# First graph layer: source scores by two one-hot products instead of a gather, and messages scattered from a ring of four groups onto four copies

### What does this kernel compute?

```python
def _L0_gnn_ref(x, edge_index, W_w, W_b, a_w, a_b):
    h = x @ W_w + W_b
    row, col = (edge_index[0], edge_index[1])      # source, destination
    a_src, a_dst = (a_w[:DIM], a_w[DIM:])
    e = h[row] @ a_src + h[col] @ a_dst + a_b
    e = jax.nn.leaky_relu(e, negative_slope=0.01)
    attention = jax.nn.softmax(e, axis=0)          # over all edges
    msg = attention * h[col]
    return jax.ops.segment_sum(msg, row, num_segments=N_NODES)
...
h = jnp.maximum(_layernorm(x, axis=-1), 0.0)
x = x + _L0_gnn_ref(h, edge_index, L0_gnn_W_w, L0_gnn_W_b, L0_gnn_a_w, L0_gnn_a_b)
...
```

### What does the change do?

The shifted-out and masked digits of each source number (low 7 bits, and the rest, below 49) are stored in DRAM beside the step's other rows at setup. `edge_weights` loads the destinations, the low digits and the high digits of 8 steps at a time, broadcast to all partitions (64 for the high digits), and makes the turned one-hots directly by a comparison with the partition's number, without TensorE. A product of the 128x68 table of source scores (column = high digit) with the low-digit one-hot gives each edge its 49 candidates in as many PSUM rows; a second product puts the destination score of the group's four blocks in rows 64 to 67; `mask` keeps the row of the high digit, and row 64+u for step u; a product with ones adds the rows up. The counts come from ScalarE's accumulated output of a copy. The duplicates are now found in `add_messages`, where `EQ` is made anyway, and the scatter's indices go into their own ring of four buffers. GpSimd waits, before each pair of scatters, until the scatters of the group before into the same two copies have landed. The zeroes are written while `edge_weights` runs, and 4 copies are zeroed, read back and added. Lines taken out of the functions printed above are left out here.

```diff
 BIG = 1.0e30
-COPIES = 8
+COPIES = 4
 TRASH = ROWS
...
@@ -249,13 +262,14 @@
                     mid = step_dst_d[1:ALL + 1, :]
                     for k, d in ((0, step_src_d), (1, mid), (3, step_first_d), (4, step_last_d)):
                         sp.dma_start(d.rearrange("(c p) e -> p c e", p=P), stepr[:, :, k, :]).then_inc(stored.h, 16)
-                    sp.dma_start(step_place_d.rearrange("(c p) e -> p c e", p=P), far).then_inc(stored.h, 16)
+                    for d, row in ((step_place_d, far), (step_lo_d, lo), (step_hi_d, hi)):
+                        sp.dma_start(d.rearrange("(c p) e -> p c e", p=P), row).then_inc(stored.h, 16)
                     sp.dma_start(step_dst_d[0:1, :], W[0:1, 0:P]).then_inc(stored.h, 16)
                     sp.dma_start(step_dst_d[ALL + 1:ALL + 2, :], W[0:1, 0:P]).then_inc(stored.h, 16)
-                    sp.wait_ge(stored.h, 16 * 8)
+                    sp.wait_ge(stored.h, 16 * 10)
                     for k, d in enumerate((step_place_d, step_first_d)):
                         sp.dma_start(quads_d[:, k * GROUP * P:(k + 1) * GROUP * P], d.rearrange("(q u) e -> q (u e)", u=GROUP)).then_inc(stored.h, 16)
-                    sp.wait_ge(stored.h, 16 * 10)
+                    sp.wait_ge(stored.h, 16 * 12)
                     sp.wait_ge(loaded.h, 16 * 6)
...
                     dve.wait_ge(rows_here[0].h, 16 * CHUNKS)
+                    V.tensor_copy(pcol64[0:64, :], pcol[0:64, :])
+                    V.tensor_scalar(pcol64[64:P, :], pcol[64:P, :], -64.0, None, ALU.add)
+                    c.link(V.tensor_copy(src_i, stepr[:, :, 0]))
+                    V.tensor_single_scalar(lo_i, src_i, P - 1, ALU.bitwise_and)
+                    c.link(V.tensor_single_scalar(hi_i, src_i, 7, ALU.arith_shift_right))
+                    V.tensor_copy(lo, lo_i)
+                    V.tensor_copy(hi, hi_i)
...
@@ -471,148 +492,193 @@
+        S2 = W[:, 5 * DIM:5 * DIM + 68]
+        zeros = T1[:, ROWS:ROWS + ROWS + P]
         def edge_weights():
...
             w = LG[:, 0:STEPS]
...
             tcols = LG[:, 2 * ALL:2 * ALL + BLOCKS]
...
+            wide = GROUP * P
+            halves = lambda k: [T2[:, (2 * k + h) * 2 * wide:(2 * k + h + 1) * 2 * wide] for h in range(2)]
+            PL, LO, HI = (halves(k) for k in range(3))
+            OT = [T2[:, 6144 + r * wide:6144 + (r + 1) * wide] for r in range(RING)]
+            LH = [T2[:, 8192 + i * wide:8192 + (i + 1) * wide] for i in range(2)]
+            M = [T2[0:68, 9216 + i * wide:9216 + (i + 1) * wide] for i in range(2)]
+            junk = [T2[:, 10240 + i * wide:10240 + (i + 1) * wide] for i in range(2)]
+            cs = [T2[:, 11264 + i * GROUP:11264 + (i + 1) * GROUP] for i in range(2)]
+            tables = T2[:, 11272:11272 + 3 * BLOCKS]
             counts = [cnt] + [tables[:, k * BLOCKS:(k + 1) * BLOCKS] for k in range(3)]
...
+            TT = [W[:, (6 + i) * DIM:(6 + i) * DIM + 68] for i in range(2)]
+            of = lambda buf, r: buf[r // 2][:, r % 2 * wide:(r % 2 + 1) * wide]
+            groups = STEPS // GROUP
+            trips = groups // RING
             with nc.Block() as block:
                 @block.gpsimd
                 def _(gp):
...
+                    gp.wait_ge(vv_done.h, vv_done.at(1))
+                    for k in range(COPIES):
+                        gp.dma_start(added_d[k].rearrange("(t p) f -> p t f", p=P),
+                                     zeros.rearrange("p (t f) -> p t f", f=DIM)).then_inc(scattered[k].h, 16)
                 @block.sync
                 def _(sp):
...
+                    def steps(m, h):
+                        for d, to in ((step_place_d, PL[h]), (step_lo_d, LO[h]), (step_hi_d, HI[h][0:64])):
+                            row = d[bass.ds(m * TURN, TURN), :].rearrange("(a s) e -> a (s e)", a=1)
+                            sp.dma_start(to, row.to_broadcast([to.shape[0], 2 * wide])).then_inc(steps_in[h].h, 16)
+                    def saved_before(j, r):
+                        k, times = (r - 1, j + 1) if r else (RING - 1, j)
+                        sp.wait_ge(hots_saved[k].h, hots_saved[k].at(16 * times))
+                        sp.sem_inc(hots_free.h, 1)
+                    def trip(j, first):
+                        for r in range(RING):
+                            n = j * RING + r
+                            sp.wait_ge(hots_made.h, hots_made.done(n))
+                            sp.dma_start(onehot_t_d[:, bass.ds(n * wide, wide)], OT[r]).then_inc(hots_saved[r].h, 16)
+                            if r or not first:
+                                saved_before(j, r)
+                            if r % 2:
+                                sp.wait_ge(masked.h, masked.done(n))
+                                steps(j * 2 + (2 + r // 2), r // 2)
+                    hots_free.lead(sp)
+                    steps(0, 0)
+                    steps(1, 1)
+                    trip(0, True)
+                    with sp.Fori(1, trips) as j:
+                        trip(j, False)
+                    saved_before(trips, 0)
+                    for h in range(2):
+                        sp.wait_ge(steps_in[h].h, steps_in[h].at(48 * (trips + 1)))
                 @block.tensor
                 def _(pe):
...
+                    scored.lead(pe)
+                    summed.lead(pe)
+                    def score(n, r):
+                        i = r % 2
+                        pe.wait_ge(hots_made.h, hots_made.done(n))
+                        pe.wait_ge(laid.h, laid.done(n))
+                        pe.wait_ge(masked.h, masked.done(n - 2))
+                        T_.matmul(bank(i)[0:68], S2, LH[i], start=True, stop=False)
+                        T_.matmul(bank(i)[0:68], TT[i], OT[r], start=False, stop=True).then_inc(scored.h, 1)
+                    def total(n, i):
+                        pe.wait_ge(masked.h, masked.done(n))
+                        pe.wait_ge(taken.h, taken.done(n - 2))
+                        for u in range(GROUP):
+                            last = T_.matmul(bank(2 + i)[:, u:u + 1], part(M[i], u), ones[0:68, 0:1], start=True, stop=True)
+                        last.then_inc(summed.h, 1)
+                    score(0, 0)
+                    with pe.Fori(0, trips) as j:
+                        for r in range(RING):
+                            n = j * RING + r
+                            score(n + 1, (r + 1) % RING)
+                            total(n, r % 2)
                 @block.scalar
                 def _(act):
...
+                    for s in (laid, taken, counted):
+                        s.lead(act)
+                    def lay(n, i, bs):
+                        act.wait_ge(scored.h, scored.done(n - 2))
+                        for u in range(GROUP):
+                            last = S_.activation(TT[i][:, 64 + u:65 + u], tcols[:, bass.ds(bs[u], 1)], ACT.Copy)
+                        last.then_inc(laid.h, 1)
+                    def count(n, i, r):
+                        act.wait_ge(hots_made.h, hots_made.done(n))
+                        act.wait_ge(count_added.h, count_added.done(n - 2))
+                        for u in range(GROUP):
+                            last = S_.activation(part(junk[i], u), part(OT[r], u), ACT.Copy, accum_out=cs[i][:, u:u + 1])
+                        last.then_inc(counted.h, 1)
+                    def take(n, i):
+                        act.wait_ge(summed.h, summed.done(n))
+                        S_.activation(w[:, bass.ds(n * GROUP, GROUP)], bank(2 + i)[:, 0:GROUP], ACT.Copy).then_inc(taken.h, 1)
+                    first = numbers_at(act, brow, 0, 2 * GROUP, BLOCKS)
+                    lay(0, 0, first[0:GROUP])
+                    lay(1, 1, first[GROUP:])
+                    count(0, 0, 0)
+                    with act.Fori(0, trips) as j:
+                        for r in range(RING):
+                            n = j * RING + r
+                            if r % 2 == 0:
+                                bs = numbers_at(act, brow, j * (RING * GROUP) + (r + 2) * GROUP, 2 * GROUP, BLOCKS)
+                            lay(n + 2, r % 2, bs[r % 2 * GROUP:r % 2 * GROUP + GROUP])
+                            count(n + 1, 1 - r % 2, (r + 1) % RING)
+                            take(n, r % 2)
                 @block.vector
                 def _(dve):
                     c = vch.on(dve)
+                    V.memset(zeros, 0.0).then_inc(vv_done.h, 1)
                     V.memset(cnt[:, :], 0.0)
+                    for h in range(2):
+                        for u in range(GROUP):
+                            V.memset(split(HI[h][64:68])[:, u::GROUP], float(u))
                     c.link(V.memset(tables, 0.0))
...
+                    for s in (hots_made, masked, count_added):
+                        s.lead(dve)
+                    def hots(n, j, r):
+                        i = r % 2
+                        dve.wait_ge(steps_in[r // 2].h, steps_in[r // 2].at(48 * j + 48))
```

(220 more changed lines are left out.)

169 lines of the change are left out of this document (13 added, 156 removed).

### What did one profiled run look like?

How to read it: one execution, slowest core, us unless ns; L and a number is a source line. 1 busy time by engine, 2 the same in 40 slices (tenths; PEclk the granted TensorE clock), 3 DMA queues, 4 the chain that set the end, 5 groups by cost and what they waited for, 6 DMA issues and landing times. The chain is left out here.

```text
span 14086.6 us, 184979 instructions
## 1 busy us (share of the span) xinstructions
PE 8075.6 (57%) x40719; PEld 6798.1 (48%) x40720; DVE 7354.0 (52%) x14767; ACT 2267.7 (16%) x6094; POOL 7605.0 (54%) x7819
## 2 busy tenths in 40 slices
PE   3777344442455546666364455556477757775776
PEld 3666344342444435555243455545355545554555
DVE  4555211113333327888788555566555555555555
ACT  0000000000111120000000000034233323332332
POOL 2777577774566507776000377700266646664665
PEclk6555566665566678888787666666788888888898
DMA  2222555555222216666343244433143433443433
GB/s 73 86 86 87 140 98 95 97 96 117 64 63 64 54 20 196 200 201 194 79 135 104 73 130 131 132 90 90 61 134 131 133 103 130 133 131 102 133 131 123
DMA packets 925604, 1563.65 MB, mean 111 GB/s; under 512 B 325712, under 2 KB 498300, under 8 KB 885232
## 3 DMA queue, kind: packets, MB, share of 16 engines
q1 hardware_dynamic: 534336, 925.36, 21.2%
q0 software_dynamic: 330160, 471.02, 15.5%
q10 hardware_dynamic: 61056, 166.75, 3.0%
HBM read 1228.10 MB, written 335.30 MB: 111 GB/s over the span
## 5 line engine op out<-in xcount | busy, mean ns | idle before, releaser
L1448 POOL DMA_INDIRECT T<-gather_d,srci x2508 | 2558.3, 1020 | 2264.3 <-PEq L70 1096.2
L1077 PE MATMUL PS<-T 128*128 x3392 | 1147.0, 431 | 1022.7 <-DMA T<-gather_d,slot_idx 468.3
L740 POOL DMA_INDIRECT added_d<-T,slot_idx x840 | 1306.7, 1556 | 364.3 <-issue 191.7
L839 DVE TENSOR_TENSOR T<-T,PS 128x128 f32 (+1 forms) x2940 | 769.3, 287 | 1362.7 <-remote 745.4
L1077 PEld LDWEIGHTS PS<-T 128*128 128x128 f32 x3392 | 779.8, 262 | 1210.5 <-issue 1149.7
L1252 PE MATMUL PS<-T 128*128 128x260 f32 (+1 forms) x3360 | 866.5, 420 | 522.8 <-DVE T L1301 318.6
L1492 PE MATMUL PS<-T,W 128*128 128x512 f32 x1248 | 815.7, 741 | 585.6 <-ACT T L1528 339.3
L1039 POOL DMA_INDIRECT T<-wide_d,slot_idx x848 | 942.8, 1112 | 380.3 <-issue 266.6
L1078 PE MATMUL PS<-T,ident 128*128 128x256 f32 (+1 forms) x3392 | 1086.1, 413 | 0.0
L512 POOL DMA_INDIRECT T<-score_d,slot_idx x848 | 856.9, 1010 | 374.1 <-issue 303.7
L1039 POOL DMA_INDIRECT T<-gather_d,slot_idx x848 | 845.6, 997 | 373.8 <-issue 362.5
(11 more groups left out here) (251 smaller groups left out, 16025.4 us busy)
## 6 DMA issues: line engine op xcount, KB each, us to landing
T<-quads_d SPq DMA_DIRECT2D x315, 1024.0 KB
T<-onehot_t_d SPq DMA_DIRECT2D x634, 256.0 KB
edge_rows_d<-T ACTq DMA_DIRECT2D x212, 512.0 KB
T<-step_src_d SPq DMA_DIRECT2D x422, 256.0 KB
T<-edge_rows_d SPq DMA_DIRECT2D x210, 512.0 KB
onehot_t_d<-T SPq DMA_DIRECT2D x212, 256.0 KB
edge_rows_d<-T ACTq DMA_DIRECT2D x212, 256.0 KB
T<-edge_rows_d SPq DMA_DIRECT2D x210, 256.0 KB
```

Source lines behind the costliest of these rows:

```text
L740: gp.indirect_dma_start(added_d[k][:, :], bass.IndirectOffsetOnAxis(ap=slot_idx[:, k:k + 1], axis=0), quad(OUT8, g)[:, u * P:(u + 1) * P], ...
L1077: T_.matmul(spot(g, u), part(quad(OT8, g), u), T2[:, bass.ds(bs[4 * g + u] * width, width)], start=True, stop=False)
L1448: gp.indirect_dma_start(part(R[n % RING], u), None, gather_d[:, :], bass.IndirectOffsetOnAxis(ap=srci[:, k:k + 1], axis=0)).then_inc(rows_ ...
```

### How long did it take before?

| what | value |
|---|---|
| time, median of 3 | 14080.44 us (14071.99 to 14122.59) |
| the profiled execution: its time, its span | 14088.39 us, 14086.6 us |
| first instruction of the loop of `edge_weights` on GpSimd | 228.28 us |
| last gather starts | 1515.4 us |
| first and last message scatter start | 1629.6 and 3354.7 us |
| store of the source scores issued (L803), VectorE goes on | 202.45 us, 227.78 us |
| zeroes for the 8 copies: first issue (L730) | 1542.36 us |
| copies read back and added (L762, L769) | 3363.45 to 3461.1 us |
| DMA share and rate, 1660 to 3360 us | 0.57, 94 GB/s |
| busy VectorE, 215 to 1530 us | 739.63 us of 1315 us |

### What did the forecast say?

GpSimd bound the old edge-weight stage, a single broadcast load the new one. Edge weights -200, store -25, scatters -75, zero fill -45, copies -44, setup +10 give -379 us: 13,700 us, range 13,560 to 13,860.

### Faster or slower?

The kernel now needs 3.8% less time.

The changed kernel takes 13561.85 us, median of 8 runs (13548.0 to 13569.73), beside 14097.25 us for the kernel before in as many runs (14064.07 to 14125.89). The ratio is 0.9621, with a 95% interval of 0.9608 to 0.9633: 3.8% faster, about 535 us. The forecast was 13,700 us with a range of 13,560 to 13,860; the time lies 2 us inside its lower edge.

A forecast was written before the change was run, and what follows sets the result against it.

The forecast's parts named there:

- Edge weights: First layer's edge-weight stage: GpSimd's gathers and index copies go, so about 1,290 us becomes about 1,090, 200 less.
- What paces the new stage: New edge-weight stage: one broadcast load of 1.25 MB under way at a time, 10 to 11 us for two groups.
- Scatters: Scatter stage: without the index copy but with two gates, 8.2 us a group becomes 7.85, 75 us less over 210 groups.
- the gates: Scatter stage: two waits for landings of scatters issued 3.7 us earlier; short waits remain, as one landed after 4.2 us.
- Zeroes: Between softmax and scatters: the zero fill leaves, 70 us less, of which perhaps 25 come back as slower loads at the start.
- Copies: After the scatters: four copies fewer to read back and add, at 11 us each, 44 us less.
- Store and setup: Ahead of the edge weights: the score store with 25 us of waiting goes, setup grows by about 10 us.
- The way to the other side: Scatter landings take 8 us, a group 11 us, adding 580 us; loads give nothing: about 14,600 us; slower by over 0.5%: 0.04.

### Why was the prediction right, and where its sizes were off?

The change made the kernel 3.8% faster, about 535 us, because GpSimd set the pace of both long stages of the first layer and lost work in both. The profiled span is 517 us shorter, and 511 us of that lie in the first layer: 205 us in the edge weights, 162 us in the scatters, 84 us between softmax and the first scatter, 44 us in reading the copies back, and 16 us ahead of the edge weights. The mechanism was the forecast one, but the saving was forecast at 379 us, so that the time lay only 2 us inside the range: the scatters gave 87 us more than their term, and the move of the zero fill 39 us more, 25 us of which is only that the forecast booked a slower start there.

**Edge weights, forecast -200 us, measured -205 us.** The claim was that the old stage was as long as GpSimd's 848 gathers with their index copies. That is shown: with the gathers put back beside the new products, into a buffer that nobody reads, the products were finished at 1,372 us while GpSimd gathered until 1,592 us, at 6.2 us a group of four, the first layer ended 299 us later, and the ratio to the kernel before rose from 0.9621 to 0.9793.

**What paces the new stage, forecast a load of which only one can be under way, 10 to 11 us for two groups; measured 9.7 us in a cycle and 10.3 us over the stage.** It takes 7.4 us from the issue of the 1.25 MB until VectorE goes on, where 8 to 9 us were forecast, and 2.3 us from there to the next issue, as forecast; VectorE waits 504 us in all for the loads. With the destinations and low digits loaded two groups earlier the stretch fell from 1,090 to 814 us at the same bytes, DMA went from 193 to 258 GB/s, and the first layer ended 267 us earlier (the kernel's ratio went from 0.9621 to 0.9374, on another chip). So the change left some 270 us lying in the order of its loads. The zero fill's 238 GB/s, taken as the rate of the load, was near enough; the sum came out right since transfer, landing and VectorE's part add up in a cycle with nothing else in it. That the stage's 1,090 us came out almost exactly has some luck in it: the cycle was shorter than forecast, and a slow start, which the forecast had booked elsewhere (below), made up for it.

**Scatters, forecast -75 us, measured -162 us: this term was mis-sized, by a factor of two.** The forecast was 7.85 us for a group of four scatters, the old 8.2 less the index copy (GpSimd's copy of the group's four indices into a small buffer, and its wait on it), but with two gates (waits, ahead of each pair of scatters, for the landings of the group before), and with short waits remaining. Measured are 7.52 us, which four scatters of 1.575 us and four gaps of 0.30 us fill. So the step that was mis-sized is the gates, some 0.3 us a group in the forecast and nothing measurable in the trace, 69 us over 208 groups: of the gaps ahead of scatters, the 171 that the profile puts down to a landing are 0.30 us on average (52.1 us in all) and the 659 others 0.31 us. With the index copy put back a group took 8.28 us, so the copy with its wait costs 0.76 us, 158 us over 208 groups, and is the cause of the term; the runs without it on the same chip took 7.53 and 7.56 us a group. Two groups fewer (208 for 210, since trips are counted otherwise) are a further 16 us that I had not seen in the diff; the two are 12 us more than the 162 us, since the group with the copy back was 0.06 us longer than in the kernel before. The Trainium skill, page "DMA: Bandwidth & Descriptors", section "Rules for kernel authors", says that an accumulating DMA's read and write are not held together, so that another accumulate on the same bytes in between is lost, and that one has to wait for the earlier one's semaphore. That is why the gates are there; no run here left them out, so the rule is not tested; the trace shows only that the gates cost nothing measurable with four copies.

**Zeroes, forecast -70 us with 25 us coming back; measured -84 us.** The stretch of softmax and what follows until the first scatter fell from 107.7 to 23.7 us. What comes back lies within the edge weights: in the first 100 us VectorE makes 15 groups' one-hots, and 20 in each later 100 us, part of which is the start itself; five groups at 5 us are the 25 us. I did not isolate it. The forecast booked them here, but they are in the 205 us above.

**Copies, forecast -44 us, measured -44 us**, at 11 us from one copy to the next before and after. **Store and setup, forecast -15 us, measured -16 us**: the wait of 25 us on the score store is gone, setup is 5 us longer and clearing buffers takes the rest.

**The way to the other side** was that each pair of scatters would wait 8 us for landings and a group take 11 us. It didn't come: a copy is used again 7.5 us after it was used last, and each landing was there within the 0.30 us that stands between any two scatters anyway, on average.

What stays open is what gathers without copies would be worth. With indices straight from the source table GpSimd made a group in 5.6 us, but every other engine slowed to one group in 33.6 us at a DMA share of 0.10, and the kernel took 14544.23 us, 1.03 of the kernel before. With the copies put back into the same written-out program it fell to 13852.8 us. So the copies are not pure loss in the gathers; by what path the gathers hold the others up, the runs don't tell. They tell where: ScalarE took up TensorE's results 18 to 19 us after they were ready and VectorE 7 to 8 us after, while their own instructions took no longer.

### What carries over to other kernels?

Where an engine's queue is the pace, count all that stands in it for a group, small copies and the wait on them too: here an index copy of four columns cost 0.76 us for each group of scatters, half the price of a scatter, and keeping the indices in a ring took it away. When the bound is removed, look for the next one in the order of issues: a load that waits for the last reader of a whole buffer set, though most of it was read two groups earlier, cost some 270 us. Price a wait by when its event comes, not by the number of waits: two gates on landings of scatters issued 3.7 us earlier left the gap between scatters at 0.30 us. And where the profile puts a wait down to an event, compare its mean with that of the gaps that waited for nothing before calling it a cost.

### What did the hardware show that I had not expected?

- Gathers issued by GpSimd one straight after the other, 1.4 us apart on average with a landing wait of two groups back, slowed VectorE, ScalarE and TensorE from 4.9 to 33.6 us a group, with the DMA engines 0.10 busy. VectorE's instructions kept their length (the mask 0.74 us); what grew was the time until TensorE's results were taken up, to 18 to 19 us by ScalarE and 7 to 8 us by VectorE. A copy and the wait on it for each four gathers, 0.2 us of work in 6.2 us, was enough to let them run at about 5 us. The Trainium skill, page "SBUF — State Buffer", section "Who interferes with whom", names the port pair of VectorE and GpSimd as the only place where engines contend. This trace shows no VectorE instruction made longer, so it shows no contention at that pair; what it shows is that TensorE's results are taken up late while GpSimd's gathers run so close together, and the cause of that stays open.
- TensorE's granted clock was 0.50 (1.2 GHz, the lower of its two levels) in the old edge weights, 0.76 on average in the new ones and 0.87 with the earlier loads, where the same 2,548 instructions of TensorE took 666 us and not 781 us. TensorE was busy for 0.72 of the stretch in the old stage and in the new one alike, and for 0.82 with the earlier loads. So the busy share alone doesn't tell the clock, and no run here separates what raised it.
